# Attention end fused with the next projection and with the layer norm; bias moved into the projected rows; projection tables in ten loads

**Trace summary.** The page is one execution under the profiler, slowest core; times in us unless marked ns, Lnnn a source line. Parts: engine busy times, 40 slices in busy tenths (PEclk is TensorE's granted clock), DMA queues, the critical chain, the costliest instruction groups (busy, mean ns, idle before and its releaser), DMA issues. The chain is left out here.

```text
span 8822.0 us, 84511 instructions
## 1 busy us (share of the span) xinstructions
PE 4974.4 (56%) x17588; PEld 3810.7 (43%) x17589; DVE 3959.5 (45%) x6997; ACT 877.5 (10%) x2210; POOL 5531.9 (63%) x5865
## 2 busy tenths in 40 slices
PE   0355555355554466676666665666656667355554
PEld 0234444244443344555444554455544545244443
DVE  2466666466667322233222342222622226466667
ACT  0000001200002000011000020000333333100000
POOL 2477771477772577755777657776377770577770
PEclk6677777777776677787778887788777788777777
DMA  2344442544442333333333333333433332544442
GB/s 97 109 118 116 118 117 62 151 118 117 117 117 74 112 105 105 105 104 104 105 105 105 103 106 105 105 105 103 122 105 105 105 105 87 157 119 118 118 119 71
DMA packets 465797, 956.30 MB, mean 108 GB/s; under 512 B 118628, under 2 KB 269288, under 8 KB 464879
## 3 DMA queue, kind: packets, MB, share of 16 engines
q0 software_dynamic: 277216, 753.12, 31.1%
q1 hardware_dynamic: 172795, 193.39, 7.2%
q10 hardware_dynamic: 15552, 7.59, 0.3%
HBM read 875.47 MB, written 84.60 MB: 109 GB/s over the span
## 5 line engine op out<-in xcount | busy, mean ns | idle before, releaser
L1359 POOL DMA_INDIRECT l1aa_messages<-table,l1aa_index x784 | 743.4, 948 | 294.6 <-issue 238.7
L1359 POOL DMA_INDIRECT l2a_messages<-table,l2a_index x784 | 743.5, 948 | 277.9 <-issue 238.7
L1359 POOL DMA_INDIRECT l1ca_messages<-table,l1ca_index x784 | 743.6, 948 | 248.7 <-issue 238.7
L1359 POOL DMA_INDIRECT l1ba_messages<-table,l1ba_index x784 | 743.3, 948 | 248.6 <-issue 238.7
L1472 PE MATMUL l1aa_sums<-l1aa_messages,l1aa_member 128*128 x1952 | 608.3, 482 | 511.0 <-SPq L1368 501.5
L997 POOL DMA_INDIRECT l0ba_messages<-table_h,l0ba_index x782 | 746.7, 955 | 238.5 <-issue 238.1
L997 POOL DMA_INDIRECT l3a_messages<-table_h,l3a_index x782 | 746.3, 954 | 238.4 <-issue 236.9
L997 POOL DMA_INDIRECT l0aa_messages<-table_h,l0aa_index x782 | 746.0, 954 | 238.4 <-issue 238.4
L1472 PE MATMUL l2a_sums<-l2a_messages,l2a_member 128*128 x1952 | 610.6, 483 | 419.0 <-ACT l2a_messages L1407 412.7
L1472 PE MATMUL l1ca_sums<-l1ca_messages,l1ca_member 128*128 x1952 | 606.8, 481 | 395.6 <-SPq L1368 390.1
L1472 PE MATMUL l1ba_sums<-l1ba_messages,l1ba_member 128*128 x1952 | 603.9, 479 | 398.2 <-SPq L1368 390.9
(11 more groups left out here) (685 smaller groups left out, 6784.6 us busy)
## 6 DMA issues: line engine op xcount, KB each, us to landing
l2b_xin<-table SPq DMA_DIRECT2D x100, 128.0 KB, 2.1
l1aa_messages<-table,l1aa_index POOLq DMA_INDIRECT x784, 2.8
l1ba_messages<-table,l1ba_index POOLq DMA_INDIRECT x784, 2.8
l1ca_messages<-table,l1ca_index POOLq DMA_INDIRECT x784, 2.8
l2a_messages<-table,l2a_index POOLq DMA_INDIRECT x784, 2.8
l0aa_messages<-table_h,l0aa_index POOLq DMA_INDIRECT x782, 2.8
l0ba_messages<-table_h,l0ba_index POOLq DMA_INDIRECT x782, 2.8
l3a_messages<-table_h,l3a_index POOLq DMA_INDIRECT x782, 2.8
```

What stands on the lines that cost most here:

```text
L1359: pool.indirect_dma_start(out=ring4[:, g % ROUND, j, 0:D], out_offset=None, in_=table, in_offset=bass.IndirectOffsetOnAxis(ap=index[:, g * ...
```

**Old kernel.**

| | us |
|---|---|
| median of 3 runs (lowest, highest) | 8811.06 (8798.18, 8813.36) |
| the profiled execution, own time | 8823.46 |
| its span in the trace | 8822.0 |
| busy over the span: POOL | 5531.9 (63%) |
| PE, PEld | 4974.4 (56%), 3810.7 (43%) |
| DVE, ACT | 3959.5 (45%), 877.5 (10%) |

**Computes.**

```python
def gat_conv(x, src, dst, W, a_src, a_dst, b):          # layer 0; edges include a self edge per node
    h = (x @ W).reshape(-1, H, C)                        # H = 4 heads of C = 64
    alpha_s = jnp.einsum('nhc,hc->nh', h, a_src)
    alpha_d = jnp.einsum('nhc,hc->nh', h, a_dst)
    e = leaky_relu(alpha_s[src] + alpha_d[dst], 0.2)
    ex = exp(e - segment_max(e, dst)[dst])
    alpha = ex / (segment_sum(ex, dst)[dst] + 1e-16)     # the weights of a node's edges sum to 1
    return segment_sum(h[src] * alpha[:, :, None], dst).reshape(-1, H * C) + b

x0 = relu(gat_conv(x, ..., W1, att_src1, att_dst1, b1))  # layer 0
x = layernorm(x + gat_conv(x0, ..., W2, att_src2, att_dst2, b2))
# layer 1: three graph convolutions; layer 2: one with batch norms; each with residual and layernorm
x = layernorm(x + L3(x))   # layer 3: attention without self edges and bias, weights times an edge value
```

**Patch.** It does this:

- `project_phase`: `xin` holds the whole table; SP issues ten loads of five tiles (640 KB each) at once, then the stores. DVE adds `bias_sb` to the row while it takes it out of PSUM (zero in the score columns; all zero in layer 3). PE's code is written out tile by tile.
- The bias is in the projected rows: the sums and the own row are weighted with weights that sum to 1 per node and head, so it comes through as it is, and the adds at the end go.
- `end_project_phase` (l0e) stands for the first attention end and the second projection. Tiles stay in `acc`; per tile ACT scales the own row's heads of tile i and takes the relu of tile i - 13 while it copies it out of PSUM; PE turns tiles from `acc`; four PSUM buffers for the products.
- `end_norm_phase` (l0n, l3n) stands for the other two ends with their layer norms. Statistics, root and norm go segment by segment, and ACT normalises (ten activations with scale and bias per segment). In layer 3 ACT also does the division by the sums, forty scalings per segment, for DVE's ten.
- `own_weights` and `weights_with_scores` hold DVE instructions that were there before, in the same order. Both attentions of layer 0 share one `acc`.

The diff, cut to its core:

```diff
 def project_phase(...):
-        xin = m.sb("xin", [P, 4, D])
+        xin = m.sb("xin", [P, NTP, D])
+        bias_sb = m.sb("bias", [P, WE])
...
-            def load(t, s, first):
-                if not first:
-                    sp.wait_ge(turned, t - 3)
-                sp.dma_start(xin[:, s, :], table_in[bass.ds(t * P, P), :]).then_inc(loaded[s], 16)
+            if bias is not None:
+                sp.dma_start(bias_sb[:, 0:D], bias.partition_broadcast(P)).then_inc(w_in, 16)
+            for n in range(NTP // LOAD):     # LOAD = 5
+                rows = table_in[n * LOAD * P:(n + 1) * LOAD * P, :].rearrange("(t p) d -> p t d", p=P)
+                sp.dma_start(xin[:, n * LOAD:(n + 1) * LOAD, :], rows).then_inc(loaded[n], 16)
...
-            pipeline(sp, (load, 0), (store, 3), slots=4)
+            pipeline(sp, (store, 0), slots=4)
...
-                dve.tensor_copy(h_out[:, s, :], h_ps[s % 2][:, 0:WE]).then_inc(h_made, 1)
+                dve.tensor_tensor(h_out[:, s, :], h_ps[s % 2][:, 0:WE], bias_sb[:], ALU.add).then_inc(h_made, 1)
...
+def end_project_phase(nc, k, name, acc, table_h, w, att_src, att_dst, bias, start_dram):
+    BEHIND = SEG + 3
...
+            for n in range(2):                                     # SP
+                load(n)                                            # h_in, 10 tiles
+            ...                                                    # w, att_src, att_dst, bias
+            for t in range(NTP):
+                if t % SEG == 0 and t // SEG + 2 < NTP // SEG:
+                    sp.wait_ge(seg_made, t // SEG + 1)
+                    load(t // SEG + 2)
+                sp.wait_ge(h_made, t + 1)
+                sp.dma_start(table_h[t * P:(t + 1) * P, :], h_out[:, t % 4, :]).then_inc(stored[t % 4], 16)
...
+            for i in range(NTP + BEHIND):                          # ACT
+                if i < NTP:
+                    ...
+                    for h in range(H):
+                        head = h_in[:, n % 2, j, h * C:(h + 1) * C]
+                        ins = act.activation(head, head, ACT.Copy, scale=zn[:, i, h:h + 1])
+                    if j == SEG - 1:
+                        ins.then_inc(h_scaled, 1)
+                t = i - BEHIND
+                if t >= 0:
+                    act.wait_ge(turned, t + 1)
+                    if t >= 2:
+                        act.wait_ge(summed, t - 1)
+                    act.activation(xt[:, t % 2, :], xt_ps[t % 2][:, 0:D], ACT.Relu).then_inc(xt_made, 1)
...
+            turn(0)                                                # PE; turn waits for seg_made at t % SEG == 0
+            for t in range(NTP):
+                if t + 1 < NTP:
+                    turn(t + 1)
+                multiply(t)                                        # waits xt_made, and h_made of t - 4
...
+            for i in range(NTP + BEHIND):                          # DVE
+                if i < NTP:
+                    ...
+                    ins = dve.tensor_tensor(row, row, repeat_inner(inv[:, i, :], C), ALU.mult)
+                    if j == SEG - 1:
+                        ...
+                        dve.wait_ge(h_scaled, n + 1)
+                        dve.tensor_tensor(here, here, h_in[:, n % 2], ALU.add).then_inc(seg_made, 1)
+                t = i - BEHIND
+                if t >= 0:
+                    dve.wait_ge(summed, t + 1)
+                    if t >= 4:
+                        dve.wait_ge(stored[t % 4], t // 4 * 16)
+                    dve.tensor_copy(k.att[:, t * 2 * H:(t + 1) * 2 * H], h_ps[t % 4][:, D:WE])
+                    dve.tensor_tensor(h_out[:, t % 4, :], h_ps[t % 4][:, 0:WE], bias_sb[:], ALU.add).then_inc(h_made, 1)
...                                                                # POOL scatters the scores as in project_phase
-def attention_end_phase(nc, k, name, acc, table_h, own, bias, residual, table_out):
+def end_norm_phase(nc, k, name, acc, table_h, own, residual, table_out, out):
...
+            for n, s, ts in segs + [(len(segs), 0, None)]:         # ACT
+                if ts is not None:
+                    scale_rows(n, s, ts)                           # h_in by zn, or in layer 3 acc by inv
+                if n:
+                    act.wait_ge(var_made, n)
+                    act.activation(var[:, last], var[:, last], ACT.Sqrt, bias=eps[:]).then_inc(root_made, 1)
+                if n >= 2:
+                    norm(n - 2, segs[n - 2][2])                    # 10 x Identity, scale=var, bias=mean
+            norm(len(segs) - 1, segs[-1][2])
...
+            for n, s, ts in segs:                                  # DVE
+                if own:
+                    ...                                            # ten multiplies by inv
+                dve.wait_ge(h_scaled, n + 1)
+                if own:
+                    st(dve.tensor_tensor(here, here, h_in[:, s], ALU.add))
+                dve.wait_ge(x_loaded[s], 16 * (n // 2 + 1))
+                ins = dve.tensor_tensor(here, here, x_in[:, s], ALU.add)
+                ins.then_inc(seg_made, 1)
+                ...                                                # ten bn_stats, seven small instructions
+                dve.sem_inc(var_made, 1)
+                if n:
+                    finish(n - 1, segs[n - 1][2])                  # waits root_made; reciprocal, -mean/std
+            finish(len(segs) - 1, segs[-1][2])
...
+        project_phase(nc, k, "l0ap", table_x, g0["W1"], g0["att_src1"], g0["att_dst1"], g0["b1"], table_h, start_dram)
+        with_acc("l0", layers_0)     # attend l0a, end_project l0e, attend l0b, end_norm l0n
...
+        project_phase(nc, k, "l3p", table_1, g3["W"], g3["w_att_src"], g3["w_att_dst"], None, table_h, start_dram)
+        with_acc("l3", layer_3)      # attend l3, end_norm l3n
```

More of the change, by code:

```diff
@@ L1561, in _ @@
             st = Steps(dve, dv)
[L1562 to L1567, removed]
+            dve.memset(bias_sb[:, 0 if bias is None else D:WE], 0.0)
+            dve.wait_ge(w_in, 64 if bias is None else 80)
+            weights_with_scores(dve, st, w_sb, att, prod)
             dve.sem_inc(w_ready, 1)
@@ L1636, in scale_rows, with norm @@
             def scale_rows(n, s, ts):
[L1638 removed]
+                if own:
+                    act.wait_ge(h_loaded[s], 16 * (n // 2 + 1))
+                    rows_in, by = h_in[:, s], zn
+                else:
+                    rows_in, by = acc3[:, ts, 0:D], inv
                 for t in range(SEG):
                     for h in range(H):
[L1641 to L1642 removed]
+                        head = rows_in[:, t, h * C:(h + 1) * C]
+                        ins = act.activation(head, head, ACT.Copy, scale=by[:, ts.start + t, h:h + 1])
                 ins.then_inc(h_scaled, 1)
[L1645 to L1650 removed]
+            def norm(n, ts):
+                act.wait_ge(norm_ready, n + 1)
+                for t in range(ts.start, ts.stop):
+                    here = acc3[:, t, 0:D]
+                    ins = act.activation(here, here, ACT.Identity, scale=var[:, t:t + 1], bias=mean[:, t:t + 1])
+                ins.then_inc(normed, 1)
             if own:
@@ L1703, in _, with finish @@
+            dve.sem_inc(weights_made, 1)
+            def finish(n, ts):
+                dve.wait_ge(root_made, n + 1)
+                st(dve.reciprocal(var[:, ts], var[:, ts]))
+                st(dve.scalar_tensor_tensor(mean[:, ts], mean[:, ts], -1.0, var[:, ts], op0=ALU.mult, op1=ALU.mult))
+                dve.sem_inc(norm_ready, 1)
             for n, s, ts in segs:
                 here = acc3[:, ts, 0:D]
-                for t in range(SEG):
-                    row = acc3[:, ts.start + t, 0:D].rearrange("p (h f) -> p h f", h=H)
-                    ins = dve.tensor_tensor(row, row, repeat_inner(inv[:, ts.start + t, :], C), ALU.mult)
@@ L1708, in _ @@
-                st(ins)
-                if own:
-                    dve.wait_ge(h_scaled, n + 1)
-                    st(dve.tensor_tensor(here, here, h_in[:, s], ALU.add))
-                if residual is None:
-                    dve.tensor_tensor(here, here, by_tile(bias_sb[:]), ALU.add).then_inc(seg_made, 1)
-                else:
-                    dve.wait_ge(*((x_biased, n + 1) if own else (x_loaded[s], 16 * (n // 2 + 1))))
-                    dve.tensor_tensor(here, here, x_in[:, s], ALU.add).then_inc(seg_made, 1)
+                if own:
+                    for t in range(ts.start, ts.stop):
+                        row = acc3[:, t, 0:D].rearrange("p (h f) -> p h f", h=H)
+                        ins = dve.tensor_tensor(row, row, repeat_inner(inv[:, t, :], C), ALU.mult)
+                    st(ins)
```

258 lines of the change are left out of this document (180 added, 78 removed).

**Outcome.** Faster: a run takes 1.2% less time than it did.

The changed kernel takes 8698.4 us (median of 4 runs, 8691.1 to 8702.5) against 8810.5 (4 runs, 8798.2 to 8813.4): ratio 0.9875, 95% interval 0.9862 to 0.9887, 112 us less. Timed again beside the versions at the end it gave 8692.6 against 8802.9, the same ratio. The forecast was 8694.

What follows compares the result with a forecast made beforehand. No engine is full; seven unchanged gather stages hold most time, POOL's issue pacing projections. Savings 10 + 80 + 24 + 10 - 7 = 117 us from the 8811 median give 8694, range 8668 to 8738.

Steps and rivals of the forecast that it cites:

- four of five steps: Savings by stage: first projection 10, fused end and projection 80, second end 24, last projection 10, last end 7 lost.
- Projections: First and last projection: DVE waits at tile 4 for stores behind loads, then POOL paces at 1.26; 10 us saved each.
- rival 1: Projections: the stores are not held behind the loads; 14 us more saved, 8680; chance 15%.
- Second norm: Second attention end with its norm: bias add leaves POOL, segments take 14.4 us; 24 us saved, bounds 18 to 27.
- Last end: Last attention end with its norm: scaling and normalising move to ACT; 7 us lost, bounds 3 to 12.
- ACT sets 36 tiles: Fused end and projection: ACT paces 36 tiles at 1.40 us, 50.4 us; the stage saves 80, bounds 64 to 86.
- nearly hidden: Fused stage: ACT's 1.40 leaves POOL 0.14 us a tile, so one slowed scatter a segment is nearly hidden.
- the scan in the earlier trace rows: Evidence for POOL slowing in the fused stage: beside the long scans a gather takes 1.94 us instead of 0.95.
- Rival 2: Fused stage: DVE's two-operand work holds POOL throughout, 1.89 us a tile; 16 us slower than forecast, 8710; chance 13%.
- The comfort that the prediction took from the attend stage: Attend stage: beside many short two-operand DVE instructions the gathers keep their 0.955 us mean, cited against POOL being held.
- Rivals 3 to 5: TensorE at low clock in fused stage, 8753, 5%; only the fusion pays, 8738, 7%; fused tile in lock-step, 8857, 4%.
- lock-step: Rival 5, fused stage: every engine waits for the one before, 4.0 to 4.6 us a tile, deciding from 3.7; chance 4%.

Runs made afterwards that it cites:

- the versions at the end: Changed kernel with ten output slots, shorter fused-stage multiplies and adds, division split between DVE and ACT, earlier norms: 8645.9 us in pairs, 8639.6 with single tiles.
- the two slot experiments: Changed kernel with ten output slots instead of four (projections 84.5 and 82.6 us), or with the projections' stores on ACT's queue (85.1 and 84.2).
- ten slots: Changed kernel with ten output slots instead of four in both projections: 84.5 and 82.6 us for 91.6 and 89.8.
- the version with single tiles: As the version with pairs, but the fused stage's multiplies and adds one tile each: 8639.6 us, ratio 0.9814 to the kernel before, fused stage 91.0.
- the versions with pairs: Changed kernel with ten slots, fused multiplies and adds by two tiles, projection six tiles behind, layer 3 division split, earlier norms: 8645.9 us, ratio 0.9822 to kernel before.

**Why the prediction was right.**

**Right in time and in four of five steps.** Projections: 9.7 and 10.0 saved for 10; the two slot experiments show the cause that was named, stores behind ten loads on one queue, and rival 1 (no hold) is what ten slots give: 14.3 less, for 14. The parts were off and made up for it, which is luck: DVE's take of tile 4 came 26.7 us after the start for 25.7, the cold TensorE cost 1.5 us for 1, and the tail behind the last scatter was 7.15 for 8.7. Second norm: 23.0 for 24; DVE's 14.7 a segment for 14.4. Last end: 7.8 lost for 7; the version with the division on DVE shows that it is its move to ACT, whose norm was a little dearer than taken (5.0 for 4.5).

**The step that failed** is the pace of the fused stage: "ACT sets 36 tiles", 1.40 a tile, with one slowed scatter a segment "nearly hidden". POOL set it, 1.52 a tile: the delay of one scatter was not 1 us, as beside the scan in the earlier trace rows, but 2.2 to 2.4, and POOL, never waiting, had nothing to hide it in. That one gather began when half of the scan was over. The first gather beside each of the three runs of four scans took 2.13 to 2.94; from the timeline of the kernel before:

```profile
...
1701.50 9.08 DVE L1160 TENSOR_TENSOR_SCAN l0b_acc<-l0b_acc 100x1024 f32<-100x1024 f32 x4 [17.98 <-DMA l0b_acc<-same_dram]
1701.67 2.94 POOL L997 DMA_INDIRECT l0ba_messages<-table_h,l0ba_index  x1 [0.30 <-issue]
...
```

It began 0.17 us into a scan of 2.3 and took two more than alone. ACT's 1.40 was mis-sized too: its tiles come 1.22 us apart where it doesn't wait, so that without the delays POOL's 1.26 would have set the pace, and in the version with single tiles all engines together keep a step of 1.30. From the first scatter to the last it took 72.9 us instead of 66.5; the shorter tail (7.1 for 8.7) gave 1.6 back, and net it is 4.4 of the 80. The reloads of segments, which the prediction had well ahead of need, made ACT wait 2.7 us in all, hidden behind POOL's backlog. Rival 2 (POOL held, 8710) had the right engine with the wrong law: it took the share of DVE's two-operand time, but fifty short adds with a larger share cost the scatters 0.1 us in all. The comfort that the prediction took from the attend stage (0.955) was of another kind: DVE's instructions there are not all short, but the long ones have an operand in PSUM (last section).

The law that the traces bear out was found after the runs, and none was made to test it: a scatter that begins while DVE runs a tensor_tensor with both operands in SBUF ends 0.83 us after that instruction, or takes 0.96 if that is later. With it all 49 scatters of the changed kernel's fused stage, and all 49 with adds of five tiles, come out within 0.06 us. So do the 49 of the changed kernel's second profile, in which one long add met its scatters otherwise (timeline):

```profile
...
1547.81 0.95 POOL L1748 DMA_INDIRECT start_dram<-k_att,k_place  x1 [0.30 <-DVE l0e_h_out L1742]
1547.85 2.83 DVE L1735 TENSOR_TENSOR l_acc<-l_acc,l0e_h_in 128x2560 f32<-128x2560 f32 x1
1549.07 2.44 POOL L1748 DMA_INDIRECT start_dram<-k_att,k_place  x1 [0.30 <-issue]
...
```

A scatter that was 0.04 us ahead of the add lost nothing, and the next, 1.22 us into it, 1.5 us. The twelve gathers beside scans in the trace of the kernel before each end 0.75 to 0.76 us after their scan: the same law with another constant. In the versions with pairs and with single tiles 45 of 49 scatters do each; the four others began at most 0.03 us after DVE's instruction, and there it was DVE that waited (0.75 for 0.68, 0.46 to 0.49 for 0.41). In the version with adds of one tile 31 scatters are of that kind, which is why none was held and the adds took 0.46 on the mean. By the law an instruction of 0.42 can cost a scatter 0.42 + 0.83 - 0.96 = 0.29 at most, one of 2.83 up to 2.7.

The Trainium skill ("SBUF — State Buffer", "Who interferes with whom") infers that a tensor_tensor with both inputs in SBUF leaves descriptor writing alone; here it doesn't leave the scatter alone (3.12 beside 2.83), and the measurement decides, though no run shows whether it is the writing of descriptors that waits. The same section of the Trainium skill says that issue order decides who blocks. With DVE first the trace agrees; with the scatter first neither was held: the add at 1547.85 took its usual 2.83 and the scatter ahead of it 0.95.

**Rivals 3 to 5** are out: TensorE held a granted clock of 0.95 between 1512 and 1584 us, every part but the last paid, and the tile step of 1.52 is far from the 3.7 of lock-step.

**Open** is which part of a scatter has to wait. It is an early one, since a scatter already running is not held by a tensor_tensor; that it reads its row numbers from SBUF there would fit, and no run shows it.

**What to carry to other kernels.**

Look at how long a single DVE instruction on SBUF is when GpSimd issues indirect DMAs next to it: cut into pieces of one tile the same work cost GpSimd 0.1 to 1.3 us in 49 scatters instead of 11.5; what counts is how much of the instruction can be left when an indirect DMA begins, not DVE's share of the time. When loads are bundled on a queue that also carries stores, give the producer as many output slots as tiles are made until the loads are through, or put the stores on another queue. Work moved from a half idle engine to one that gets a second job has to be added up per segment on both: the division cost nothing on DVE and was the bound on ACT.

**What the runs showed of the hardware.**

That a DVE instruction with its operands in SBUF holds up a scatter that begins beside it is told above. An operand in PSUM or a memset doesn't do it; the changed kernel beside the gathers of layer 1, timeline, and a group of the second attend stage of the kernel before:

```profile
...
2808.17 11.06 DVE L1446 MEMSET l1a_acc<- 128x13200 f32 x1 [2.70 <-issue]
...
2808.95 0.95 POOL L1359 DMA_INDIRECT l1aa_messages<-table,l1aa_index  x1 [0.30 <-issue]
...
2852.25 1.23 DVE L1424 TENSOR_TENSOR l1aa_member<-l1aa_operands,l1aa_local 128x1024 f32<-128x1024 f32 x1
...
2852.71 0.95 POOL L1359 DMA_INDIRECT l1aa_messages<-table,l1aa_index  x1 [0.30 <-issue]
...
```

```profile
...
L1148 DVE TENSOR_TENSOR l0ba_messages<-l0ba_messages,l0ba_turn_ps 128x2048 f32<-128x2048 f32 x100 | 221.8, 2280 | 1.6 <-ACT l0ba_messages L1082 1.6
...
```

The memset of 11.06 us and the tensor_tensor of 1.23, whose first operand lies in PSUM, leave the gathers at 0.95; by the law the second one would take 1.60. In the 800 us from 2803 on 64 gathers began with over 0.4 us of such a tensor_tensor left, and none took over 0.96. Beside the multiplies of 2.28 us in the attend stage, one operand in `turn_ps` in PSUM, 169 gathers began, and none of them took over 0.96 either. A tensor_scalar on 2560 columns of float32 takes 1.50 where tensor_tensor takes 2.83. A store on ACT's queue doesn't wait for loads that were issued before it on SP's: it was through 20.4 us after the stage's start, the tenth load of 640 KB in 27.6.
